# The last block of a three-stage decoder kernel in two halves of the tokens

## The chip, the cores and the metric

One Trainium2 chip, 8 cores. Each core computes one of the 8 batch elements, a sequence of 512 tokens by 256 channels; no core reads what another wrote. The metric is the device time of the slowest core in microseconds (us). All data are 32-bit floats.

## The reference

Per batch element, with x of 512 x 256:

```
x = x + mamba6(layernorm(x))          # six recurrent layers, then a layer norm with ln_w, ln_b
x = x + mlstm(layernorm(x), ctx)      # q from x, k = v = ctx; 4 heads of 64 channels
x = x + ffn(layernorm(x))             # (silu(x wg) * (x wu)) wd, 768 hidden

# mlstm, per head, s = 512 positions:
cs    = cumsum(log_sigmoid(f))                       # forget gate from [q, k, v]
log_D = cs_t - cs_s + i_s   for s <= t, else -inf    # i: input gate from [q, k, v]
m     = rowmax(log_D);  D = exp(log_D - m)
C     = (q k^T / 8) * D
h     = (C / (max(|rowsum(C)|, exp(-m)) + 1e-6)) v
out   = (h - mean(h)) * rsqrt(var(h) + 1e-6) * outnorm_scale     # over the head's 64 channels
```

## The kernel before

The program has three blocks, with a wait of all engines between them. The first loads weights and the first norm's input (x_nat, lines 85 to 213). The second runs the six recurrent layers (lines 215 to 812); it ends near 717 us. The third, from line 814 on, is what the change rewrites. In the third block each engine has its own list of instructions, written out by hand, and works through it in that order; semaphores join the lists. Tokens lie in LC = 4 chunks of P = 128 on the partitions, or channels on the partitions with 512 tokens along the free axis.

In order, the block does the following. DVE is the engine that computes norms, PE multiplies and transposes, ACT copies out of PSUM and does exponentials, POOL helps at the start.

- The recurrent layers' output xT is transposed to tokens (L1033), its statistics are taken, and x1 = centred * rstd + xb is formed (L1183). xb = x + ln_b is made on POOL (L931) from xin, which SyncE loads again from memory at the start of the block (L909).
- The second norm of x1 (L1153, L1158, L938, L940, L1164), transposed to channels by PE (L1027) and kept as qt by ACT (L953): the queries. The context is transposed likewise into ct (L1041, L949).
- Gates for all 512 tokens: two products with ct (L1050) and two with qt (L1054), then logs on ACT (L959 to L963), a running sum, ga and a running maximum on DVE (L1199 to L1210), each on 4 partitions by 512 tokens.
- Attention, head by head. max_spread (L1061) puts the running maximum on all partitions. diagonal (L1218) and head_decays (L970, L972) make D in dm. query_key (L1068) gives four blocks of keys, of 512, 384, 256 and 128 queries, in four PSUM banks. weigh (L1228) multiplies the two, attend (L1079) multiplies with v, with a column of ones for the row sum. keep_ot (L978), o_transposes (L1089) and keep_o (L982) bring the head's output back to tokens. PE sends one head of query_key ahead of attend.
- head_norm and add_head on DVE for one head at a time (L1235 to L1264), 4 chunks each, with head_rstd on ACT (L987, L989) between. The heads' order on DVE puts head_norm(h - 2) behind weigh(h).
- The third norm over x2, transposes (L1027), x2t (L1014), then the feed-forward: for each of HC = 6 chunks of 128 hidden channels gate_up (L1128) makes four products of 512 columns, tanh on ACT (L1019) and two steps on DVE (L1299, L1302) make hid, and down (L1134) follows one chunk later. The sums with x2 (L1305) are stored in two pieces (L915).

Of the kernel before, what the change touches and what calls it, by code (L numbers as in the profile page):

```python
def build(nc, x, ctx_1024, rms_w, W_in, conv_w, conv_b, W_x, W_dt, b_dt, A_log, Dp, W_out, ln_w, ln_b,
# [8 lines left out]
    ALU = mybir.AluOpType  # L10
# [23 lines left out]
    with top:  # L34
# [19 lines left out]
        GATES = F_AT + NH  # L54
        lnw = sb(top, "lnw", [P, D])
# [6 lines left out]
        with mamba:  # L62
# [22 lines left out]
            with ExitStack() as s1:  # L85
                x_nat = sb(s1, "x_nat", [P, LC, D])
# [727 lines left out]
        with ExitStack() as s3:  # L814
            HW = DH + 1
            DM = 3
            MASKED = -1.0e30
            onorm = sb(s3, "onorm", [P, D])
# [4 lines left out]
            xin = sb(s3, "xin", [P, LC, D])  # L823
# [8 lines left out]
            tok_stats = sb(s3, "tok_stats", [P, LC, 6])  # L832
            tok_mv = sb(s3, "tok_mv", [P, LC, 2])
            tok_rstd = sb(s3, "tok_rstd", [P, LC])
# [9 lines left out]
            dm = sb(s3, "dm", [P, DM, LC, L])  # L844
            ot = sb(s3, "ot", [HW, 2, L])
            osb = sb(s3, "osb", [P, NH, LC, HW])
            head_stats = sb(s3, "head_stats", [P, NH, LC, 6])
            head_mv = sb(s3, "head_mv", [P, NH, LC, 2])
            den = sb(s3, "den", [P, NH, LC])
            kk = sb(s3, "kk", [P, NH, LC])  # L850
            scaled_o = sb(s3, "scaled_o", [P, LC, D])
            gate_t = sb(s3, "gate_t", [P, 2, L])
# [3 lines left out]

            TOK_BANK, CT_BANK, Q_BANK, GATE_BANK, GE_BANK = 0, 2, 4, 6, 7
            QK_BANK, OT_BANK, O_BANK, M_BANK = 0, 4, 5, 6  # L860
            X2_BANK, DOWN_BANK, FFN_BANK, FFN_BUFS = 0, 0, 2, 3

            onorm_in, xin_in, gates_in, tail_set, neg_set = (
                sem("onorm_in"), sem("xin_in"), sem("gates_in"), sem("tail_set"), sem("neg_set"))
            xb_done, tok_tr, stats_done, mv_done, ln3_log, ln3_rstd = (
                sem("xb_done"), sem("tok_tr"), sem("stats_done"), sem("mv_done"), sem("ln3_log"), sem("ln3_rstd"))
            centred_done, x1_done, nrm_done = sem("centred_done"), sem("x1_done"), sem("nrm_done")
# [9 lines left out]
            head_stats_done, head_mv_done, scaled_o_done = (  # L877
                sem("head_stats_done"), sem("head_mv_done"), sem("scaled_o_done"))
            den_step, kk_half, kk_var, kk_log, kk_rs, kk_done = (
                sem("den_step"), sem("kk_half"), sem("kk_var"), sem("kk_log"), sem("kk_rs"), sem("kk_done"))  # L880
            x2_done, x2_tr, x2t_done = sem("x2_done"), sem("x2_tr"), sem("x2t_done")
            gate_mm, up_mm, tanh_done, silu_done, hid_done = (
                sem("gate_mm"), sem("up_mm"), sem("tanh_done"), sem("silu_done"), sem("hid_done"))
            down_mm, o_ready, stored = sem("down_mm"), sem("o_ready"), sem("stored")

            def halves(bank, j):

                return ps[:, bank + j // 2, (j % 2) * D:(j % 2 + 1) * D]

            def banks(bank):  # L890
                return ps[:, bank:bank + DC, :]

            def m_bank(h):
                return ps[:, M_BANK + h % 2, :]

            def o_bank():
                return ps[:, O_BANK, 0:LC * HW].rearrange("p (j d) -> p j d", j=LC)

            def row(h, i):

                return dm[:, h % DM, i, 0:L - i * P], ps[:, QK_BANK + i, i * P:L]

            def ffn_banks(c):
                return FFN_BANK + 2 * (c % FFN_BUFS), FFN_BANK + 2 * (c % FFN_BUFS) + 1

            with nc.Block() as block:
                @block.sync
                def _(sp):
                    sp.dma_start(xin[:], x[0].rearrange("(j p) d -> p j d", p=P)).then_inc(xin_in, 16)  # L909
                    sp.dma_start(onorm[:], outnorm_scale.partition_broadcast(P)).then_inc(onorm_in, 16)  # L910

                    for half in range(LC // 2):
                        sp.wait_ge(o_ready, 2 * (half + 1))
                        tokens = out[0, half * 2 * P:(half + 1) * 2 * P]
                        sp.dma_start(tokens.rearrange("(j p) d -> p j d", p=P), o_sb[:, 2 * half:2 * half + 2, :]).then_inc(stored, 16)  # L915
                    sp.wait_ge(stored, 16 * (LC // 2))

                @block.gpsimd
                def _(pool):

                    pool.wait_ge(gate_w_in, 32)
                    pool.tensor_tensor(gate_w[:, DC:2 * DC, :], gate_w[:, DC:2 * DC, :], gate_w[:, 2 * DC:GK, :], ALU.add).then_inc(gate_w_set, 1)
                    pool.memset(ones[:], 1.0).then_inc(tail_set, 1)
                    pool.memset(later[:], 0.0).then_inc(tail_set, 1)
                    pool.wait_ge(tail_set, 2)
                    pool.affine_select(out=later[:], in_=later[:], compare_op=ALU.is_ge, fill=MASKED, base=0,
                                       pattern=[[1, P]], channel_multiplier=-1).then_inc(tail_set, 1)
                    pool.wait_ge(ln_in, 32)
                    pool.wait_ge(xin_in, 16)
                    for j in range(LC):  # L930
                        pool.tensor_tensor(xb[:, j, :], xin[:, j, :], lnb[:], ALU.add).then_inc(xb_done, 1)  # L931

                @block.scalar
                def _(act):
                    def rstd_of(k):

                        act.wait_ge(mv_done, k)
                        act.activation(tok_rstd[:], tok_mv[:, :, 1], ACT.Ln, bias=eps[:, 0:1]).then_inc(ln3_log, 1)  # L938
                        act.wait_ge(ln3_log, k)
                        act.activation(tok_rstd[:], tok_rstd[:], ACT.Exp, scale=-0.5).then_inc(ln3_rstd, 1)  # L940
# [7 lines left out]
                    act.wait_ge(ctx_tr, 1)  # L948
                    act.activation(ct[:], banks(CT_BANK), ACT.Copy).then_inc(ctx_t_done, 1)  # L949
                    rstd_of(2)  # L950
                    for k in range(DC):
                        act.wait_ge(q_tr, k + 1)
                        act.activation(qt[:, k, :], ps[:, Q_BANK + k, :], ACT.Copy).then_inc(qt_done, 1)  # L953


                    act.wait_ge(gates_in, 32)
                    act.wait_ge(gates_mm, 1)
                    f = slice(F_AT, GATES)
                    act.activation(f_log[f], ps[f, GATE_BANK, :], ACT.Abs, bias=gate_bias[f, 1:2]).then_inc(f_abs, 1)  # L959
                    act.wait_ge(f_abs, 1)  # L960
                    act.activation(f_log[f], f_log[f], ACT.Exp, scale=-1.0).then_inc(f_exp, 1)
                    act.wait_ge(f_exp, 1)
                    act.activation(f_log[f], f_log[f], ACT.Ln, bias=1.0).then_inc(f_ln, 1)  # L963

                    def head_decays(h):


                        act.wait_ge(diag_done, LC * (h + 1))
                        for i in range(LC - 1):
                            act.activation(dm[:, h % DM, i, P:L - i * P], m_bank(h)[:, (i + 1) * P:L], ACT.Exp,  # L970
                                           bias=ga_tok[:, i, h:h + 1]).then_inc(off_done, 1)
                        act.activation(dm[:, h % DM, :, 0:P], dm[:, h % DM, :, 0:P], ACT.Exp).then_inc(decays, 1)  # L972

                    def keep_ot(h):
                        act.wait_ge(av_mm, h + 1)
                        if h >= 2:
                            act.wait_ge(o_tr, h - 1)
                        act.activation(ot[:, h % 2, :], ps[0:HW, OT_BANK, :], ACT.Copy).then_inc(ot_done, 1)  # L978

                    def keep_o(h):  # L980
                        act.wait_ge(o_tr, h + 1)
                        act.activation(osb[:, h], o_bank(), ACT.Copy).then_inc(o_done, 1)  # L982

                    def head_rstd(h):

                        act.wait_ge(kk_var, h + 1)
                        act.activation(kk[:, h], kk[:, h], ACT.Ln, bias=eps[:, 1:2]).then_inc(kk_log, 1)  # L987
                        act.wait_ge(kk_log, h + 1)
                        act.activation(kk[:, h], kk[:, h], ACT.Exp, scale=-0.5).then_inc(kk_rs, 1)  # L989

                    act.wait_ge(ga_tr, 1)
                    act.activation(ga_tok[:], ps[:, GE_BANK, 0:LC * NH].rearrange("p (j h) -> p j h", j=LC), ACT.Copy).then_inc(ga_tok_done, 1)
                    act.wait_ge(ga_tok_done, 1)
                    head_decays(0)
                    head_decays(1)
                    act.wait_ge(ge_diff, 1)
                    act.activation(ge[:], ge[:], ACT.Exp).then_inc(ge_done, 1)
                    for h in range(NH + 1):
                        if h + 2 < NH:
                            head_decays(h + 2)  # L1000
# [334 lines left out]
```

## Time and profile before

| | us |
|---|---|
| median of 3 runs | 831.21 |
| lowest, highest | 823.74, 835.41 |
| the profiled execution | 823.2 |
| its span, slowest core (6) | 821.4 |
| its span, fastest core (3) | 813.5 |

PE is busy for 83% of the span, DVE 80%, ACT 75%, POOL 73%. Nearly all of that is the second block. Times below are counted from the start of the span of the core they are read on. "PEclk" is the TensorE clock that was granted, as a share of 2.4 GHz: 0.50 is 1.2 GHz, 1.00 is 2.4 GHz. A matmul of 32-bit floats is two records of PE. The chain of waits lists, in order of time, what ended the work at each step: the start, the length, and the engine, tile and line. A row "A <-B" is work or idle time that B released.

### The profile page before, as it was taken

The numbers are of one execution on the slowest core, as the hardware profiler recorded it, in microseconds if no ns is written. First come the engines' busy times: TensorE is split into PE (matmuls) and PEld (weight loads), VectorE is DVE, ScalarE is ACT, GpSimd is POOL, SyncE is SP. The second block draws the span as 40 slices with busy tenths as digits, with TensorE's granted clock in tenths as the row PEclk, the third lists the DMA queues.
The fourth block names the chain that finished last, engine by engine and source line by source line (L and its number), as shares of the span: only waits on it lengthen the run. The fifth ranks groups of instructions, "written<-read, shape, count | busy, mean of one in ns | idle before, by whom it ended". The sixth has DMA issues, their size and how long they took to land. (4 is left out here: it accounts for less than half of the span.)

```text
span 821.4 us, 12598 instructions; the slowest of 8 cores (813.5 to 821.4 us)
## 1 busy us (share of the span) xinstructions
PE 685.5 (83%) x4004; PEld 562.8 (69%) x4004; DVE 654.3 (80%) x849; ACT 617.4 (75%) x1334; POOL 598.4 (73%) x351
## 2 busy tenths in 40 slices
PE   1759989979888898798898887988998887959688
PEld 0647778768777787687777777877787775824344
DVE  3147898998989989988989899899888899654832
ACT  3268978988979899888798898897978988423320
POOL 2069999989899898999789998989897799110000
PEclk9978899999999999998999999999989995975889
DMA  7040300401304004004021030020210300000000
GB/s 160 0 117 0 117 1 1 117 1 21 97 1 103 15 1 117 1 18 101 1 72 46 1 117 2 2 103 2 61 43 2 104 1 0 6 28 0 1 0 26
DMA packets 19332, 32.99 MB, mean 40 GB/s; under 512 B 7874, under 2 KB 12802, under 8 KB 19268
## 3 DMA queue, kind: packets, MB, share of 16 engines
q1 hardware_dynamic: 17394, 32.14, 14.5%
q8 instruction: 33, 0.54, 0.3%
q10 hardware_dynamic: 1874, 0.05, 0.1%
q14 instruction: 31, 0.25, 0.1%
HBM read 31.46 MB, written 0.72 MB: 39 GB/s over the span
## 5 line engine op out<-in xcount | busy, mean ns | idle before, releaser
L768 DVE TENSOR_TENSOR_SCAN hb<-da,hb 128x512 f32<-128x512 f32 x384 | 455.4, 1210 | 33.0 <-ACT da L476 22.6
L700 POOL TENSOR_TENSOR hb<-dx,b_all 128x1024 f32<-128x1024 f32 x192 | 449.6, 2367 | 4.0 <-PE ht L597 2.2
L476 ACT ACTIVATE da<-delta,neg_a 128x255 f32<-128x255 f32 x768 | 328.7, 468 | 33.2 <-DVE hb L768 31.5
L597 PE MATMUL ht<-ident,hb 128*128 128x128 f32 x1536 | 235.0, 284 | 39.6 <-DVE acc L782 17.3
L597 PEld LDWEIGHTS ht<-ident,hb 128*128 128x128 f32 x1536 | 186.4, 146 | 73.8 <-DVE hb L768 47.6
L782 DVE SCALAR_TENSOR_TENSOR acc<-ht,c_tok,acc 128x512 f32<-128x512 f32 x120 | 87.9, 733 | 22.6 <-PE ht L597 21.6
L722 POOL TENSOR_TENSOR acc_p<-acc_p,scaled 128x1024 f32<-128x1024 f32 x36 | 85.0, 2360 | 27.9 <-ACT scaled L510 27.9
L548 PE MATMUL fr<-sq,w_in 128*128 128x256 f32 x384 | 95.1, 387 | 10.8 <-DVE sq L748 10.7
L499 ACT ACTIVATE kept<-ht,c_tok 128x512 f32<-128x512 f32 x144 | 97.4, 677 | 8.7 <-PE ht L597 8.3
L560 PE MATMUL fr<-xs,conv_diag 128*128 128x256 f32 x384 | 90.1, 379 | 0.0
L548 PEld LDWEIGHTS fr<-sq,w_in 128*128 128x128 f32 x384 | 69.7, 193 | 21.5 <-issue 11.6
L614 PE MATMUL fr<-ident,kept 128*128 128x128 f32 x576 | 83.3, 279 | 0.0
L560 PEld LDWEIGHTS fr<-xs,conv_diag 128*128 128x128 f32 x384 | 69.0, 189 | 9.4
L614 PEld LDWEIGHTS fr<-ident,kept 128*128 128x128 f32 x576 | 69.4, 144 | 3.9 <-issue 1.4
L671 POOL TENSOR_TENSOR dx<-delta,xc 128x512 f32<-128x512 f32 x24 | 30.1, 1274 | 37.7 <-ACT delta L450 37.7
L510 ACT ACTIVATE scaled<-ht,c_tok 128x512 f32<-128x512 f32 x72 | 48.4, 672 | 0.0
L645 PE MATMUL fr<-yg,w_out 128*128 128x256 f32 x192 | 46.1, 384 | 0.4 <-DVE yg L790 0.4
L540 PE MATMUL fr<-sq,mean_mat 128*128 128x256 f32 x48 | 15.1, 442 | 27.6 <-ACT sq L413 27.6
L645 PEld LDWEIGHTS fr<-yg,w_out 128*128 128x128 f32 x192 | 34.6, 190 | 4.9 <-issue 0.6
L625 PE MATMUL fr<-xc,d_diag 128*128 128x256 f32 x96 | 31.6, 459 | 5.9 <-ACT c_tok L463 5.9
L432 ACT ACTIVATE xc<-fr 128x512 f32<-128x512 f32 x24 | 14.3, 597 | 26.3 <-PE fr L561 26.3
L540 PEld LDWEIGHTS fr<-sq,mean_mat 128*128 128x128 f32 x48 | 9.1, 211 | 31.3 <-DVE xT L796 15.6
(159 smaller groups left out, 696.5 us busy)
## 6 DMA issues: line engine op xcount, KB each, us to landing
b_all<-b_dram SPq DMA_DIRECT2D x48, 512.0 KB, 8.0
w_in<-in_L_attn_W_in SPq DMA_DIRECT2D x1, 1024.0 KB
w_int<-in_L_ffn_w_gate SPq DMA_DIRECT2D x3, 256.0 KB, 10.0
w_int<-in_L_ffn_w_up SPq DMA_DIRECT2D x3, 256.0 KB, 10.4
w_int<-in_L_ffn_w_down SPq DMA_DIRECT2D x3, 256.0 KB, 8.8
x_nat<-in_x SPq DMA_DIRECT2D x1, 512.0 KB, 3.6
w_out<-in_L_attn_W_out SPq DMA_DIRECT2D x1, 512.0 KB
v<-in_ctx SPq DMA_DIRECT2D x4, 128.0 KB, 6.1
```

Source lines behind the costliest of these rows:

```text
L476: last = act.activation(da[:, at % DA, t0, 1:], delta[:, s % 2, c, 1:], ACT.Exp, scale=neg_a[:, c, n:n + 1])
L499: act.activation(kept[:, k % KEPT, j, :], src, ACT.Copy, scale=c).then_inc(kept_done, 1)
L510: act.activation(dst, src, ACT.Copy, scale=c).then_inc(scaled_done, 1)
L548: last = pe.matmul(bank(kind, p)[:, piece, :], w_in[:, k, at:at + P], u[:, k, :], start=k == 0, stop=k == DC - 1)
L560: pe.matmul(out_, conv_diag[:, c, k, :], xs[:, c, at:at + T], start=k == 0, stop=False)
L597: last = pe.transpose(ht[:, (JB * m + j) % HT, c * P:(c + 1) * P], hb[:, m % HB, c, j * P:(j + 1) * P], ident[:])
L614: last = pe.matmul(y_bank(p)[:, i, j * P:(j + 1) * P], part[:, j, c * P:(c + 1) * P], ident[:], start=False, stop=last_part and j == JB - ...
L645: last = pe.matmul(bank("o")[:, piece, :], w_out[:, c, piece * P:(piece + 1) * P], yg[:, c, :], start=c == 0 and piece == 0, stop=c == EC ...
L700: pool.tensor_tensor(hb[:, m % HB], dx[:, s % 2], b_all[:, turn % B_SLOTS, n % BN, :].unsqueeze(1).broadcast_to([P, EC, T]), ALU.mult).the ...
L722: pool.tensor_tensor(acc_p[:], acc_p[:], scaled[:, (k - s - 1) % 2], ALU.add).then_inc(pool_added, 1)
L768: dve.tensor_tensor_scan(flat(h), flat(decays), flat(h), 0.0, ALU.mult, ALU.add).then_inc(scanned, 1)
L782: dve.scalar_tensor_tensor(sum_, h, c, sum_, ALU.mult, ALU.add).then_inc(y_added, 1)
```

## The change

The third block is rewritten for two halves of 256 tokens, b = 0 and 1, of JH = 2 chunks each.

- x_nat, the input loaded in the first block, lives to the end, and xb is made from it by two operations on POOL (add_bias) instead of four from xin. The second load of x is gone.
- The three norms are made per half (six sets of statistics instead of three), as are queries, gates, running sum and running maximum; the second half's scans start from the last column of the first half's.
- Attention runs over 8 units u = 4 b + h: the four heads of the first half, then those of the second. A first-half unit has two key blocks (256 and 128 queries), a second-half unit four (256, 256, 256, 128). query_key goes in 12 pieces over three PSUM banks and is sent two units ahead of attend. weigh takes two key blocks in one instruction. There are two halves of max_spread, ga and ge columns.
- ot is kept and transposed for two heads at a time. Head norm is made once per half for all four heads: 8 bn_stats, 8 bn_aggr, the small steps on 8 columns, then four operations on 128x512 with broadcast operands (centre_heads, add_heads) in place of 8 on 64 columns per head.
- For the second half, the inverse roots of the head norm and of the third norm are made on POOL by an add and a pow with -0.5, in place of Ln and Exp on ACT.
- The feed-forward has 12 steps of half the width: gate and up share one PSUM bank, three banks are used in turn. The first half's steps are interleaved with head norm, third norm and transposes of the second.

The order of the new lists, and the new functions that the steps below speak of:

```diff
+    def weigh(u):
+        ...
+        for part in qk_parts(u):
+            ...
+            size = T + (P if part == b else T)
+            dve.scalar_tensor_tensor(decay, ps[:, QK_BANK + n % 3, 0:size], DH ** -0.5, decay, ALU.mult, ALU.mult).then_inc(c_done, 1)
+    # vector
+    tok_stats_of(0, 1)
+    centre(0, 1)
+    first_norm(0, 1)
+    stats_of(x1_block, 0, 2)
+    tok_stats_of(1, 3)
+    normalise(x1, 0, 2, ln3_rstd, 2)
+    centre(1, 3)
+    first_norm(1, 3)
+    stats_of(x1_block, 1, 4)
+    normalise(x1, 1, 4, ln3_rstd, 4)
+    gates(0)
+    diagonal(0)
+    diagonal(1)
+    max_difference(0)
+    for u in range(UNITS):
+        weigh(u)
+        if u == 1:
+            gates(1)
+        if u + 2 < UNITS:
+            diagonal(u + 2)
+        if u == 2:
+            max_difference(1)
+        if u == 5:
+            head_stats_of(0)
+            centre_heads(0)
+        if u == 6:
+            add_heads(0, kk_rs)
+            stats_of(x2_block, 0, 5)
+    normalise(x2, 0, 5, ln3_rstd, 5)
+    hidden(0)
+    head_stats_of(1)
+    hidden(1)
+    centre_heads(1)
+    add_heads(1, kk_pow)
+    hidden(2)
+    stats_of(x2_block, 1, 6)
+    hidden(3)
+    normalise(x2, 1, 6, last_rstd, 1)
+    for n in range(4, HC):
+        hidden(n)
+    output(0)
+    for n in range(HC, HALVES * HC):
+        hidden(n)
+    output(1)
+    # tensor, from the transposed context on
+    queries(0)
+    for b in range(HALVES):
+        context_gates(b)
+    query_gates(0)
+    queries(1)
+    query_gates(1)
+    query_key(0, 0)
+    query_key(1, 0)
+    ga_columns(0)
+    max_spread(0)
+    max_spread(1)
+    query_key(2, 0)
+    for u in range(UNITS):
+        if u == 2:
+            ge_columns(0)
+            ga_columns(1)
+        if u + 2 < UNITS:
+            max_spread(u + 2)
+        attend(u)
+        if u == 3:
+            ge_columns(1)
+        until = qk_index(u, qk_parts(u)[-1]) + 4
+        while sent < min(until, QKS):
+            query_key(*order[sent])
+            sent += 1
+        if u % 2 == 0 and u:
+            o_transposes(u // 2 - 1)
+    to_channels(X2_BANKS[0], 0, 2 * JH, x2_tr)
+    o_transposes(UNITS // 2 - 1)
+    for n in range(HALVES * HC):
+        gate_up(n)
+        if n == HC - 1:
+            to_channels(X2_BANKS[1], 1, 3 * JH, x2_tr)
+        if n:
+            down(n - 1)
+    down(HALVES * HC - 1)
+    # scalar, its last part
+    keep_ot(2)
+    heads_rstd(0)
+    unit_decays(7)
+    rstd_of(5)
+    act.preload_act_table_set("exp_and_others")
+    keep_o(2)
+    keep_x2(0)
+    keep_ot(3)
+    keep_o(3)
+    for n in range(HALVES * HC):
+        gate_tanh(n)
+        if n == HC - 2:
+            keep_x2(1)
```

## Rows read from the trace of the kernel before

**Rows 1.** Spans of the cores and mean granted clock, slowest and fastest.
```profile
core 3: 813.5 us, clock 0.950
...
core 6: 821.4 us, clock 0.940
```

**Rows 2.** Windows of core 6: busy time of each engine, PEclk, DMA.
```profile
core 6: us, PE busy (x) PEld busy (x) DVE busy (x) ACT busy (x) POOL busy (x), PEclk, DMA share, GB/s
716.90:727.60 10.70, 4.84 (x44) 2.95 (x44) 7.63 (x24) 3.52 (x7) 4.36 (x8) 0.97 0.22 63
...
773.90:785.20 11.30, 2.43 (x13) 1.86 (x13) 8.82 (x53) 4.31 (x11) 0.00 (x0) 0.69 0.00 0
785.20:788.20 3.00, 3.00 (x4) 1.45 (x5) 0.00 (x0) 0.43 (x1) 0.00 (x0) 0.50 0.00 0
788.20:818.10 29.90, 29.81 (x93) 17.35 (x92) 9.06 (x15) 3.58 (x6) 0.00 (x0) 1.00 0.00 0
```

**Rows 3.** Chain of waits to the first diagonal: start, us, what.
```profile
716.94 3.71 DMA xin<-in_x
...
722.75 0.06 DVE x L1183
...
728.09 1.77 PE ps L1027 x7
...
742.98 1.14 DVE dm L1218 x4
```

**Rows 4.** Chain of waits from the attention to the feed-forward.
```profile
747.53 4.56 PE ps L1068 x8
...
753.88 4.21 PE ps L1079 x8
...
765.66 2.35 PE ps L1068 x8
...
776.66 0.07 DVE den L1235
...
778.26 0.78 DVE scaled_o L1253 x4
...
785.20 8.72 PE ps L1128 x16
...
799.08 1.73 PE ps L1134 x8
800.81 3.43 PE ps L1128 x8
```

**Rows 5.** Timeline of PE, last heads: start, us, what, idle time before.
```profile
771.24 0.47 PE L1089 MATMUL ps<-ident,ot 65*128 65x65 f32 x4 [0.68 <-ACT ot L978]
771.55 2.32 PE L1079 MATMUL ps<-dm,v 128*65 128x512 f32 x8
```

**Rows 6.** Windows of core 6 in the attention, by granted clock.
```profile
747.50:753.80 6.30, 6.30 (x17) 4.23 (x16) 3.79 (x11) 2.39 (x6) 0.00 (x0) 0.50 0.00 0
753.80:758.00 4.20, 4.20 (x9) 1.59 (x8) 0.00 (x0) 0.18 (x1) 0.00 (x0) 0.53 0.00 0
758.00:761.20 3.20, 3.20 (x10) 1.60 (x10) 1.98 (x6) 1.45 (x4) 0.00 (x0) 0.99 0.00 0
761.20:764.50 3.30, 3.30 (x10) 1.43 (x9) 2.44 (x18) 1.26 (x4) 0.00 (x0) 0.50 0.00 0
764.50:775.00 10.50, 9.13 (x42) 4.86 (x40) 8.34 (x52) 3.41 (x10) 0.00 (x0) 1.00 0.01 2
```

**Rows 7.** Groups by form, DVE, last block: count, busy us, mean ns.
```profile
L1228 DVE SCALAR_TENSOR_TENSOR dm<-ps,dm 128x512 f32<-128x512 f32 x4 | 2.8, 692 | 2.2 <-PE ps L1068 1.9 <-issue 0.3
...
L1228 DVE SCALAR_TENSOR_TENSOR dm<-ps,dm 128x384 f32<-128x384 f32 x4 | 2.2, 550 | 0.5 <-PE ps L1068 0.5
```

**Rows 8.** Groups by form, POOL, whole span.
```profile
L671 POOL TENSOR_TENSOR dx<-delta,xc 128x512 f32<-128x512 f32 x24 | 30.1, 1274 | 37.7 <-ACT delta L450 37.7
...
L709 POOL TENSOR_TENSOR hb<-hb,carry 128x8 f32<-128x8 f32 x48 | 10.5, 218 | 3.8
```

More of the change, by code:

```diff
@@ new lines, in gate_bank, with off_count, qk_index, qk_parts @@
+            def gate_bank(b):
+                return ps[:, GATE_BANK + b, 0:T]
+            def off_count(u):
+                return sum(1 if v < NH else 3 for v in range(u + 1))
+            def qk_index(u, part=0):
+                return u if u < NH else NH + 2 * (u - NH) + part
+            def qk_parts(u):
+                return range(1) if u < NH else range(2)
+            def key_row(u, i):
+                b = u // NH
+                start = max(0, i * P - b * T)
+                return start, dm[:, u % DM, i, 0:T - start]
@@ L926, in _ @@
+                    pool.wait_ge(tail_set, 3)
                     pool.affine_select(out=later[:], in_=later[:], compare_op=ALU.is_ge, fill=MASKED, base=0,
                                        pattern=[[1, P]], channel_multiplier=-1).then_inc(tail_set, 1)
[L928 to L931, printed above, removed]
+                    pool.wait_ge(kk_var, HALVES)
@@ new lines, in _ @@
+                    rstd_of(3)
+                    keep_context(1)
+                    keep_q(0)
+                    rstd_of(4)
+                    act.wait_ge(gates_in, 32)
+                    forget_gate(0)
+                    keep_q(1)
+                    keep_ga(0)
+                    unit_decays(0)
+                    unit_decays(1)
+                    exp_ge(0)
+                    unit_decays(2)
+                    forget_gate(1)
+                    keep_ge(0)
+                    keep_ot(0)
@@ new lines, in to_channels, with queries, context_gates, query_gates @@
+                        last.then_inc(done, 1)
+                    def queries(b):
+                        to_channels(Q_BANK + b, b, JH * b, q_tr)
+                    def context_gates(b):
+                        for k in range(DC):
+                            pe.wait_ge(ctx_t_done, k + 1)
+                            pe.matmul(gate_bank(b)[0:GATES], gate_w[:, DC + k, :], ct[:, k, half(b)], start=k == 0, stop=False)
+                    def query_gates(b):
+                        pe.wait_ge(qt_done, b + 1)
+                        for k in range(DC):
+                            last = pe.matmul(gate_bank(b)[0:GATES], gate_w[:, k, :], qt[:, k, half(b)], start=False, stop=k == DC - 1)
+                        last.then_inc(gates_mm, 1)
@@ new lines, in attend @@
+                    def attend(u):
+                        b, h = divmod(u, NH)
+                        g = u // 2
+                        pe.wait_ge(c_done, qk_index(u, qk_parts(u)[-1]) + 1)
+                        if u == 0:
+                            pe.wait_ge(qt_done, HALVES)
+                        elif u % 2 == 0:
+                            pe.wait_ge(ot_done, g)
+                        out_ = ps[0:HW, OT_BANK, (u % 2) * T:(u % 2 + 1) * T]
+                        rows = JH * (b + 1)
+                        for i in range(rows):
+                            start, weights = key_row(u, i)
+                            last = pe.matmul(out_[:, start:T], v1[:, i, h, :], weights, start=i == 0, stop=i == rows - 1)
+                        last.then_inc(av_mm, 1)
@@ new lines, in gate_up @@
+                    def gate_up(n):
+                        b, c = divmod(n, HC)
+                        if n < FFN_BUFS:
+                            pe.wait_ge(c_done, QKS)
+                        else:
+                            pe.wait_ge(hid_done, n - FFN_BUFS + 1)
+                        pe.wait_ge(x2t_done, b + 1)
+                        for w, at in ((wg, 0), (wu, T)):
+                            for k in range(DC):
+                                last = pe.matmul(ps[:, ffn_bank(n), at:at + T], w[:, k, c * P:(c + 1) * P], x2t[:, k, half(b)],
+                                                 start=k == 0, stop=k == DC - 1)
+                        last.then_inc(gate_mm, 1)
@@ new lines, in down @@
+                    def down(n):
+                        b, c = divmod(n, HC)
+                        pe.wait_ge(hid_done, n + 1)
+                        for j in range(JH):
+                            at = b * T + j * P
+                            last = pe.matmul(two_chunks(DOWN_BANK + b)[:, j, :], hid[:, c, at:at + P], wd[:, c, :],
+                                             start=c == 0 and j == 0, stop=c == HC - 1 and j == JH - 1)
+                        if c == HC - 1:
+                            last.then_inc(down_mm, 1)
@@ L1042, in _ @@
                                                  start=True, stop=True)
-                    last.then_inc(ctx_tr, 1)
+                        last.then_inc(ctx_tr, 1)
+                    queries(0)
                     pe.wait_ge(gate_w_set, 1)
-                    pe.wait_ge(ctx_t_done, 1)
-                    gates = ps[0:GATES, GATE_BANK, :]
-                    for k in range(DC):
-                        pe.matmul(gates, gate_w[:, DC + k, :], ct[:, k, :], start=k == 0, stop=False)
-                    to_channels(Q_BANK, 0, q_tr)
@@ L1115, in _ @@
-                    o_transposes(NH - 2)
-                    attend(NH - 1)
-                    o_transposes(NH - 1)
-                    to_channels(X2_BANK, 1, x2_tr)
-                    def gate_up(c):
-                        if c >= FFN_BUFS:
-                            pe.wait_ge(hid_done, c - FFN_BUFS + 1)
-                        for w, bank, done in ((wg, ffn_banks(c)[0], gate_mm), (wu, ffn_banks(c)[1], up_mm)):
-                            for k in range(DC):
-                                pe.wait_ge(x2t_done, k + 1)
-                                last = pe.matmul(ps[:, bank, :], w[:, k, c * P:(c + 1) * P], x2t[:, k, :], start=k == 0, stop=k == DC - 1)
-                            last.then_inc(done, 1)
@@ L1131, in down @@
-                    def down(c):
-                        pe.wait_ge(hid_done, c + 1)
-                        for j in range(LC):
-                            last = pe.matmul(halves(DOWN_BANK, j), hid[:, c, j * P:(j + 1) * P], wd[:, c, :],
-                                             start=c == 0 and j % 2 == 0, stop=c == HC - 1 and j % 2 == 1)
-                            if c == HC - 1 and j % 2:
-                                last.then_inc(down_mm, 1)
-                    gate_up(0)
-                    for c in range(1, HC):
-                        gate_up(c)
-                        down(c - 1)
@@ L1143, in _ @@
-                    down(HC - 1)
+                    query_key(2, 0)
+                    sent = 3
+                    order = [(u, part) for u in range(UNITS) for part in qk_parts(u)]
+                    for u in range(UNITS):
[13 more added lines that the diff above has]
+                            o_transposes(u // 2 - 1)
@@ L1303, in _ @@
[L1303 to L1305 removed]
+                        dve.wait_ge(head_mv_done, b + 1)
+                        dve.tensor_tensor(kk[:, j2, :], den_h, head_mv[:, j2, :, 1], ALU.mult).then_inc(kk_half, 1)
+                        dve.wait_ge(kk_half, b + 1)
+                        dve.tensor_tensor(kk[:, j2, :], den_h, kk[:, j2, :], ALU.mult).then_inc(kk_var, 1)
```

593 lines of the change are left out of this document (305 added, 288 removed).

## The prediction

> **What bounds the kernel now.** I read the spans of the cores first [rows 1]: core 6 is the slowest, 821.4 us; its profiled execution took 823.2 us, so 1.8 us lie outside the span. The diff leaves all loops over the state (up to 716.9 us) as they are and rewrites only the last block, so the windows of that block come next [rows 2]. It lasts 104.5 us. The matrix product of the feed-forward at the end is dense (PE 29.81 of 29.90 us). The 11.3 us before it hold only 2.43 us of PE and 8.82 of DVE: the head norm of the last heads, add_head and the third norm run one after the other. The first 10.7 us hold 4.84 us of PE. So of the 104.5 us there are two stretches, 22 us in all, in which PE waits; elsewhere it is busy, much of it at 0.50 of its clock. The chain of waits then shows who ends the two stretches: first the transfer of xin and the adds on POOL behind it [rows 3], then the DVE chain from the denominators to the third norm [rows 4].
>
> **What the clock does.** In the attention PE is busy without a gap from 747.5 to 761 and yet has 0.50 until 757.7 [rows 6]: spread matmuls and query-key products (747.5 to 753.8) left it at half clock, it rose to full near the end of the first attend (753.8 to 758.0), fell after a spread and a query-key at full clock, rose again after the next attend, and then held 1.00 through gaps of 0.9 us. Core 3, with the higher mean clock, has a span 7.9 us shorter [rows 1].
>
> **Prices.** A head's 1280 columns of query-key cost 4.56 us at half clock and 2.35 at full, attend 4.21 and 2.32, a spread of 512 columns 0.86 at full clock, as one of the four products in the 3.43 us of a chunk, and 1.72 at half [rows 4, 5]. The halves keep the columns: a head in the first half has 384 of them, in the second 896, a spread 256 each. So PE's work does not shrink: a unit costs 1.37 + 1.26 + 0.86 = 3.5 us cold in the first half and 3.19 + 2.95 + 0.86 = 7.0 in the second; the instructions get narrower, 384 columns on DVE cost 0.55 against 0.69 for 512 [rows 7].
>
> **Part 1, start to the first diagonal.** x_nat stays in SBUF, so add_bias(0) on POOL can start at 717 and needs about 1.3 us, as POOL's other operation on 512 elements [rows 8]. DVE then runs, at 0.42 us for a step of 256 elements (the slope of rows 7; I take 0.35 for a bn_stats of that width): stats, centre and x1 of half 0 to 720.3, its second stats to 721.3, stats of half 1 to 722.2, normalise half 0 to 722.9. Before, the first x1 stood at 722.75 [rows 3]. PE gets its first queries at 722.6 instead of 728.1 [rows 3]. Four context products, half 0's queries, both 256 wide, end at about 727.9 (3.4 us cold and then 0.85 warm). Forget gates, sums and maxima of 256 columns instead of 512 take about 3.6 us in place of 6; forget_gate(0) stands ahead of keep_q(1) on ACT, so PE's query_gates(1) waits until 729.9, which hides behind gates(0) on DVE. The first diagonal starts at about 733.0, against 742.98 [rows 3]: **-10.0 us**. A missed early add costs at most the 3.7 us of the transfer it replaces.
>
> **Part 2, first diagonal to the end of the last attend.** Before: 742.98 to 773.9, 30.9 us. After, on PE, all cold: 4 x 3.5 + 4 x 7.0 = 42.0, plus four groups of gate columns at 0.9 and four of o_transposes at 0.65, less what stands before the diagonal (two query-keys, a column group, a spread: 4.5) and the last o_transposes: 43 us. If the clock rises at the first long attend (unit 4, from about 753), the rest is no longer PE's: behind the spread of unit 7 DVE has, in its order, diagonal 0.6, head_stats_of(0) 2.5 (a head's 1.6 us for four blocks [rows 4], with eight blocks' statistics but one set of small steps), centre_heads 1.4, weigh(6) 1.24, add_heads 1.65, statistics 1.0, weigh(7) 1.24, together 9.6 us, and attend(7) waits for it. That ends attend(7) at 770.6 to 772, against 775.1 all cold. I take 773: a stretch of 40.0 us, **+9.1**. So the halves pay back nearly all of the earlier start: work that ran at full clock from 758 on runs at half clock, or waits for head norm on DVE. What was hidden before stays hidden: ACT's six exponentials a head instead of four are under half of PE's time.
>
> **Part 3, last attend to the feed-forward.** The three norms' steps of half 0 are done by then, but PE's queue still holds to_channels (0.9 cold) and o_transposes(3), which waits for keep_ot(3), and that stands behind keep_x2(0) on ACT (0.6 each). Sum: 0.9 + 0.6 + 0.6 + 0.7 = 2.8 us against 773.9 to 785.2, 11.3: **-8.5**. Note what the change does not do: no gate_up is issued before the last attend, so the feed-forward overlaps only head norm and third norm of half 1, not attention.
>
> **Part 4, the feed-forward.** Before 32.85 us (785.20 to 818.05, of which 3.0 at half clock [rows 2]). Its products are 3.43 a chunk of gate_up and 1.73 of down at full clock [rows 4], and half of each in each of 12 steps, the same 31 us. Into hidden(0..4) of half 0 the DVE order puts head_stats_of(1) 2.5 (before hidden(1)), centre and add_heads 3.0 (before hidden(2)), statistics 1.0 (before hidden(3)), normalise 0.7 (before hidden(4)). With three banks PE is two steps ahead; counting both queues step by step it waits 0.5 us in down(1) and 1.35 in down(2), and 0.5 for the second half's transposes: 35.2 us, **+2.35**. The two pow pairs on POOL are shown by no row; the nearest POOL operation in size (8 elements) is 0.22 us, one of 512 elements 1.3 [rows 8]. At 0.25 they hide (2.3 us of slack at the first, 0.6 at the second); at 1.3 they cost 2 us more. I take nothing, being nearest in size to the first.
>
> **Sum.** -10.0 + 9.1 - 8.5 + 2.35 = -7.0 us; output and store are unchanged in length. Span 821.4 - 7.0 = 814.4, execution 816.2, ratio 0.9915. The three times of before lie at 823.7, 831.2 and 835.4, so the profiled one is a low one; on the median the forecast is **824.2 us**. About 2% (16.6 us) is what a measurement of this kernel tells from no change.
>
> **Where a page and a row part.** The clock stood at half through 10 us of matmuls with 4 or 64 rows of operands and rose only in the attends [rows 6]. The Trainium skill (TensorE: Matmul & The Clock Gate, Loop structure matters more than you think) says that dense back-to-back matmuls keep the engine warm, and only waits between them cool it. By that rule the new order, with two units' products always queued, would run its attention at full clock: that is the first rival. The same section speaks against part 4, whose stalls lie between matmuls: that is the third. So far the rows side with neither in full.
>
> **Rivals.**
> 1. The attention runs at full clock almost throughout. PE then has 26 us and DVE is the bound: diagonals 4.5, weigh 7.2, the second half's gates with their waits 6, maximum differences 0.9, head norm to statistics 6.55, 25 us from the diagonal at 733.0, so attend(7) ends at about 760, the feed-forward starts warm at 762.7, takes 33.7 and the span ends 21.7 us earlier: 809.3 on the median. For it: narrower gaps than before. Against it: 747.5 to 758 at 0.50 while busy [rows 6]. Chance 0.14.
> 2. The overlap gives nothing: the early x is matched by a longer attention (43 us instead of 40) and slow stalls, POOL's among them. Span -3 to +3, about 831. Chance 0.08.
> 3. Slower: the stalls in half 0's feed-forward drop the clock, so its 15.5 us of products cost up to 31. Beyond the 1.5 us already in the sum, +14 us, net +7: 838. It decides from 7 us of half-clock feed-forward more than before. Against it: 1.00 was held through gaps of 0.9 us every 3.3 [rows 5, 6]; the new stalls are 0.5 and 1.35. Chance 0.08, of which 0.03 beyond +2%.
> 4. My sum: 0.70, itself 3 to 11 us faster.
>
> **The numbers.** Faster by over 2%: most of rival 1 (0.10) and the edge of mine, 0.12. Slower by over 2%: 0.03. Within 2%: 0.85. The range reaches from just inside rival 1 to just inside rival 3, 811 to 834 us.
>
> **What would show it.** Right: first dm on DVE 15 to 17 us after the block's first transposes instead of 26; the granted clock at 0.50 from there to unit 4; no PE work between attend(7) and gate_up but transposes, under 3 us; two PE stalls behind hidden in half 0; 34 to 36 us of feed-forward. Wrong: clock 1.00 in the first four units (rival 1), a pow on POOL over 1 us, or a feed-forward over 38 us (rival 3). The slowest core may change, as the clock differs by core.

## The result, and the profile after

| | before | after |
|---|---|---|
| median, us (19 runs each) | 834.9 | 821.0 |
| ratio of undisturbed runs | | 0.9895 [0.9848, 0.9942] |
| slowest core of the profiled execution | 821.4 | 819.2 |
| median of its eight cores | 817.7 | 812.9 |

The new kernel is 1.05% faster, and the interval ends below 1; by the bound of 2% that stands in the prediction it counts as no change. In some executions the cores of one die, or of both, run at a lower granted clock and take some per cent longer; the ratio compares the executions without this, the medians hold all of them. The forecast was a ratio of 0.9915. The spans of the profiled execution after, to be read against [rows 1]:

```profile
core 0: 819.2 us, clock 0.933
core 1: 819.1 us, clock 0.937
...
core 7: 809.1 us, clock 0.951
```

Seven cores lay between 813.5 and 820 us before. Now six lie between 809.1 and 816.0, and cores 0 and 1 stand 3 us above them. Both profiled executions can be compared in stages counted from the block's first transposes of xT. That takes out where the second block happened to end on each core. Median of the eight cores, with the lowest and highest in brackets:

| us after the first transposes | before | after | forecast, after |
|---|---|---|---|
| first diagonal | 24.1 (23.1 to 26.0) | 15.9 (14.2 to 17.1) | 16.0 |
| end of last attend | 54.4 (52.1 to 56.9) | 55.8 (54.4 to 59.3) | 56.0 |
| first gate_up | 65.8 | 57.7 | 58.8 |
| end of last down | 98.2 (95.3 to 101.0) | 93.0 (90.8 to 100.2) | 94.0 |

The forecast column adds up the prediction's terms from core 6. Where the text below gives the length of a stage, it is the median of the eight cores' own lengths, which can differ from a difference of two rows of the table. So measured, the attention, from the first diagonal to the end of the last attend, took 30.1 us before and 41.0 after (38.5 to 42.1), the feed-forward 32.4 and 34.4.

Core 7 after, in windows cut at those points, answers to [rows 2]:

```profile
core 7: us, PE busy (x) PEld busy (x) DVE busy (x) ACT busy (x) POOL busy (x), PEclk, DMA share, GB/s
731.00:769.50 38.50, 35.31 (x128) 21.64 (x127) 21.11 (x68) 15.28 (x43) 0.00 (x0) 0.69 0.00 1
769.50:771.40 1.90, 0.73 (x9) 0.49 (x7) 0.00 (x0) 1.08 (x2) 0.00 (x0) 1.00 0.00 0
771.40:805.80 34.40, 32.78 (x151) 27.21 (x149) 17.12 (x58) 5.49 (x14) 2.76 (x4) 1.00 0.02 8
736.00:755.50 19.50, 19.50 (x55) 11.90 (x55) 7.22 (x18) 6.83 (x21) 0.00 (x0) 0.50 0.00 1
```

The gap of 11.3 us between attention and feed-forward is 1.9 us. The last line is the price: 19.5 us of the attention in which PE is never idle and never above half clock ("cold" below; "warm" is full clock). The same places in the chain of waits of core 7, against [rows 3] and [rows 4]:

```profile
717.53 1.05 DVE x L1299 x2
...
727.96 1.05 PE ps L1114 x4
...
731.25 0.35 DVE dm L1343
...
752.01 3.18 PE ps L1167 x8
...
758.32 1.02 DVE head_stats L1366 x8
...
763.11 3.17 PE ps L1167 x8
...
767.78 1.73 PE ps L1167 x8
769.50 0.45 PE ps L1100 x4
...
771.11 0.46 PE ps L1180 x4
771.57 1.79 PE ps L1192 x8
```

No DMA stands in it, x1 comes from DVE 2.5 us after the start, and from 758 on DVE's head norm (L1366) stands ahead of attend(6) (L1167 at 763.11): with the clock up, PE waits for DVE. That attend then takes 3.17 us, the half-clock length, and attend(7) 1.73.

Core 0, the slowest, differs in two stretches:

```profile
core 0: us, PE busy (x) PEld busy (x) DVE busy (x) ACT busy (x) POOL busy (x), PEclk, DMA share, GB/s
...
782.00:815.00 33.00, 32.35 (x124) 26.29 (x122) 14.12 (x35) 4.33 (x11) 2.76 (x4) 0.81 0.03 8
734.00:771.00 37.00, 36.69 (x104) 21.26 (x102) 18.41 (x60) 12.62 (x39) 0.00 (x0) 0.50 0.00 1
```

Its clock rose only at 771.5, behind attend(6). Its feed-forward then ran at a granted 0.81, a third level that the feed-forward of the profile before does not hold: 38.9 us against 34.4 on core 7. That costs this execution some 3 us on the slowest core (core 5, at full clock, has 816.0).

### The profile page after: what moved, and what is told of

It reads as the page before. It is cut to its first block and busy times, and to the rows that moved or that the text cites. A ratio compares the mean times of both kernels' runs of the same rounds, so it can differ in the third digit from the quotient of the medians.

```text
span 819.2 us, 12805 instructions; the slowest of 8 cores (809.1 to 819.2 us)
## 1 busy us (share of the span) xinstructions
PE 695.8 (85%) x4100; PEld 581.3 (71%) x4100; DVE 652.5 (80%) x823; ACT 619.5 (76%) x1353; POOL 600.1 (73%) x354
## 3 DMA queue, kind: packets, MB, share of 16 engines
q1 hardware_dynamic: 16866, 31.62, 11.8%
## 5 line engine op out<-in xcount | busy, mean ns | idle before, releaser
L548 PE MATMUL fr<-sq,w_in 128*128 128x256 f32 x384 | 95.7, 389 | 10.8 <-DVE sq L748 10.7
L645 PE MATMUL fr<-yg,w_out 128*128 128x256 f32 x192 | 46.1, 384 | 0.4 <-DVE yg L790 0.4
```

Of the source, the lines that this page charges most:

```text
L548: last = pe.matmul(bank(kind, p)[:, piece, :], w_in[:, k, at:at + P], u[:, k, :], start=k == 0, stop=k == DC - 1)
L645: last = pe.matmul(bank("o")[:, piece, :], w_out[:, c, piece * P:(piece + 1) * P], yg[:, c, :], start=c == 0 and piece == 0, stop=c == EC ...
```

## Experiments

Two accounts of the attention were open. **Theory A**: the clock stays low because most of the products have few rows of operands (spreads 4, query-keys 64), however densely they follow; DVE is the next bound. **Rival B**: the pattern of waits, narrower pieces or the number of instructions holds it down, or the time lies elsewhere. The stages are those of the table above, on the eight cores of each profile.

### Query-keys with 128 rows

A copy of the queries in which the other head's rows are zero makes each query_key contract over 128 rows; the products are the same.

```diff
+ qz[rows, i, :, half(b)] <- qt[rows, :, half(b)]     # POOL, four copies, rest zero
- ct[at:at + DH, h // 2, keys], qt[at:at + DH, h // 2, queries]
+ ct[:, h // 2, keys],          qz[:, h % 2, h // 2, queries]
```

> The changed kernel, but query_key takes all 128 rows of ct and a copy of qt (qz, made by POOL) in which the other head's 64 rows are zero; same result, same columns. Theory A (the attention runs at half clock because of what its products are: 4 and 64 rows): the granted clock is 1.00 from the first units, attention is bound by DVE, last attend ends 46 to 50 us after the first transposes instead of 54 to 59, ratio to the kernel before about 0.980. Rival B (the clock follows only how closely PE is fed): the clock stays at 0.50 as in the changed kernel, the end of the last attend stays or comes up to 3 us later, since neighbouring heads' products can no longer share the array; ratio 0.990 to 0.994.

Measured: 0.9808 [0.9687, 0.9929] of before, which leaves open whether it passes 2%. Core 6:

```profile
core 6: us, PE busy (x) PEld busy (x) DVE busy (x) ACT busy (x) POOL busy (x), PEclk, DMA share, GB/s
732.60:761.00 28.40, 24.44 (x128) 16.97 (x127) 21.01 (x68) 15.15 (x43) 0.00 (x0) 1.00 0.00 1
```

The attention of this core runs at 1.00, where core 7 of the new kernel had 0.69. All eight cores have 1.00 from the first diagonal up to a wait of 2.3 us for weigh(6); on five of them, though not on this one, the clock falls behind that wait, which makes 0.94 of their attention. It takes 29.2 us in the median of the cores instead of 41.0. It also starts 0.9 us later, so the last attend ends 9.7 us earlier; the last down ends 10.7 us earlier, 0.9 of it because no core ran its feed-forward at 0.81. PE has more gaps now (24.44 of 28.40 us busy) and still the full clock, so density of instructions was not what it lacked. This is Theory A, for the query-keys: the spreads still had 4 rows.

### Spreads with 128 rows too

```diff
- neg_sel[:, h:h + 1].broadcast_to([NH, P]), gm[:, half(b)]   # 4 rows
+ neg_sel[:, h:h + 1].broadcast_to([P, P]),  gm[:, half(b)]   # 128, zero below
```

> e2 and, besides, max_spread with 128 rows (gm and neg_sel zero below their four rows), so that no product of the attention has few rows. Theory A (e2 already took what the clock can give; DVE bounds its attention): last attend ends 45 to 47 us after the first transposes, as in e2 (46.0 median), granted clock of the attention 0.94 or above. Rival B (the four-row spreads still cost clock, above all between the gates and the first units): the attention is 2 us or more shorter than in e2.

One run: 805.9 us, all cores between 799.3 and 804.1. The last attend ends 46.1 us after the start, against 46.0 with the query-keys alone: the stretch is 1.3 us shorter in the median, but it starts 1.5 us later. Core 6 and its chain of waits:

```profile
core 6: us, PE busy (x) PEld busy (x) DVE busy (x) ACT busy (x) POOL busy (x), PEclk, DMA share, GB/s
732.70:760.50 27.80, 23.18 (x128) 17.29 (x128) 21.01 (x68) 15.14 (x43) 0.00 (x0) 1.00 0.01 1
```

```profile
749.98 0.34 DVE dm L1358
...
750.39 1.02 DVE head_stats L1381 x8
...
754.58 0.56 DVE dm L1371
...
755.18 1.73 PE ps L1181 x8
...
757.58 1.17 DVE dm L1371 x2
...
758.79 1.73 PE ps L1181 x8
```

PE lost 1.3 us of work on core 6, and the last attend came no earlier: attend(6) at 755.18 waits behind diagonal, head norm and weigh on DVE, as part 2 of the prediction listed them. At full clock DVE's order sets the end.

### The same query-keys in the kernel before

> The kernel before the change, with the wide query_key of e2 only. Theory A (rows of the products decide the clock): clock 1.00 from the first or second head's query_key, the 20 us of attention at half clock shrink to 10 to 12, the end is 6 to 9 us earlier, ratio 0.990. Rival B (how closely PE is fed decides): clock and time as before, ratio 1.000.

Edit as in the first experiment, on the kernel before. Measured: 0.9894 [0.98, 0.9987]. The attention takes 26.0 us instead of 30.1, at a granted 0.83 on core 0:

```profile
core 0: us, PE busy (x) PEld busy (x) DVE busy (x) ACT busy (x) POOL busy (x), PEclk, DMA share, GB/s
737.00:763.00 26.00, 24.41 (x82) 11.92 (x81) 19.13 (x85) 11.20 (x28) 0.00 (x0) 0.83 0.01 1
763.00:774.30 11.30, 2.43 (x12) 1.86 (x12) 8.85 (x54) 4.27 (x11) 0.00 (x0) 0.65 0.00 0
774.30:806.60 32.30, 32.27 (x96) 18.65 (x96) 9.01 (x14) 4.05 (x7) 0.00 (x0) 0.97 0.00 0
```

So padding gave back 4.1 us in the order before and 11.8 in halves; with it in both, halves are still 3.2 us longer (29.2 against 26.0), although their clock is the higher. If what padding gives back is taken as the share of the clock, 7.7 us more of it and those 3.2 make up the 10.9 us by which the attention grew.

The ratio is the expected one, the stages are not: the clock was to be full from the first or second head, and the end 6 to 9 us earlier. On core 0 it fell to 0.50 at 735.6, in the spreads, and rose at 745.8, behind a whole query_key of 128 rows that took the half-clock length:

```profile
735.19 3.42 PE L1070 MATMUL ps<-gm,neg_sel 4*128 4x512 f32 x4
...
741.51 4.54 PE L1077 MATMUL ps<-qz,ct 128*128 128x512 f32 x8
```

These spreads still had 4 rows, of 512 columns; whether they hold the clock down in this order was not tried. What this order does settle: it sends the query-keys of one head at a time, so padding took no overlap of neighbouring heads away (the last section has that overlap), and the clock rose all the same. In this profile six cores, 2 to 7, ran their feed-forward at 0.81, and that hid the gain there: the last down ended at 99.1 us in the median, against 98.2. Core 4, its feed-forward:

```profile
775.40:813.00 37.60, 37.59 (x96) 21.15 (x96) 9.00 (x14) 3.97 (x7) 0.00 (x0) 0.82 0.00 0
```

### The load of x put back

```diff
+ sp.dma_start(xin[:], x[0]...).then_inc(xin_in, 16)
+ pool.wait_ge(xin_in, 16)
- xb <- x_nat + lnb
+ xb <- xin + lnb
```

> The changed kernel, but with x loaded again (xin) at the start of the last block and xb made from it, as before the change. The load took 4.9 us from issue to landing before the change, add_bias(0) 1.3 us behind it, so the first x1 moves from 2.3 us after the block's first transposes to about 6.3. Theory A (the start lies on the path): first diagonal, end of the last attend and the end all come about 4 us later than in the changed kernel, ratio to the kernel before about 0.994. Rival B (the attention's clock and DVE absorb what the start gains, as they absorbed most of the earlier diagonal): the diagonal moves 4 us, the end under 1 us, ratio 0.990.

Measured: 0.9914 [0.9843, 0.9984]; the first diagonal 19.7 us after the start instead of 15.9, and every later stage later by 3.7 to 4.7. The load holds 3.43 us of the chain of core 0:

```profile
715.14 3.43 DMA xin<-in_x
```

The 3.7 us that the prediction gave the transfer are all on the path in halves: Theory A. The ratio cannot show it, since the intervals of the two kernels overlap: by the ratio alone Rival B would not be out.

### x kept, nothing else

> The kernel before the change with x_nat kept in SBUF and used for xb, and nothing else of the change. Theory A (the start is a chain of waits): first diagonal 3 to 4 us earlier than before (24.1 us after the first transposes, median of cores), and all behind it as much earlier: last down at about 94.5 against 98.2. Rival B (the clock takes it back): last down at 97 or later.

The kernel before with x_nat in place of xin. One run: the first diagonal 22.7 us after the start instead of 24.1, the last attend 53.5 instead of 54.4, the last down 97.7 instead of 98.2. That is 1.4 where 3 to 4 were expected, and the end is where Rival B had it. The timeline of core 1, whose block starts at 715.2:

```profile
716.51 2.78 POOL L928 TENSOR_TENSOR xb<-x_nat,lnb 128x256 f32<-128x256 f32 x4
719.16 0.87 DVE L1180 SCALAR_TENSOR_TENSOR x<-centred,tok_rstd,xb 128x256 f32<-128x256 f32 x2
```

Its x1 comes 4.0 us after the start against 5.8 on core 6 before (716.9 to 722.75 [rows 3]). The adds stand behind POOL's other opening work (gate weights and constants), but nothing waits for them: DVE goes from the statistics and centring of all four chunks, which end at 719.2, into x1 without a gap. The same edit is worth 1.4 us in whole tokens and 3.8 in halves: with halved norms DVE comes to x1 earlier, 2.5 us after the start, and so an add that is ready gains more. The rest of part 1's 8.2 us was not tried by itself; what is left of the change there are the 256-column norms, gates and scans.

### No overlap of head norm and feed-forward

```diff
+ gate_up(0): pe.wait_ge(nrm_done, 4 * JH)
  normalise(x2, 0, 5, ln3_rstd, 5)
+ head_stats_of(1); centre_heads(1); add_heads(1, kk_pow)
+ stats_of(x2_block, 1, 6); normalise(x2, 1, 6, last_rstd, 1)
  hidden(0) ... hidden(5)        # without those between
```

> The changed kernel, but head norm, its adds and the third norm of the second half all stand ahead of the first hidden on DVE, and PE begins the feed-forward only behind them. Theory A (the gain is the head norm laid beside the feed-forward): the feed-forward starts 8 to 10 us later, is 2 to 3 us shorter without the waits in it, and the end is 6 to 8 us later: ratio to the kernel before 0.996 to 1.000. Rival B (the gain is the earlier start; the overlap is paid back by PE's waits in the feed-forward): end within 2 us of the changed kernel, ratio 0.990.

Measured: 1.0109 [0.9983, 1.0235] of before, the last down 12.2 us later than in the new kernel, where 6 to 8 were expected. 1.7 us of that stand there at the last attend already, before the edit bears on anything. Core 3:

```profile
core 3: us, PE busy (x) PEld busy (x) DVE busy (x) ACT busy (x) POOL busy (x), PEclk, DMA share, GB/s
771.00:783.40 12.40, 0.88 (x8) 0.51 (x6) 6.95 (x33) 1.46 (x3) 3.58 (x4) 0.65 0.00 0
783.40:818.60 35.20, 34.67 (x148) 29.10 (x148) 10.70 (x25) 5.09 (x13) 0.00 (x0) 0.93 0.02 8
```

```profile
778.90 0.17 DVE L1403 TENSOR_TENSOR kk<-kk,den 128x8 f32<-128x8 f32 x1 [1.56 <-POOL kk L959]
782.62 0.73 DVE L1276 TENSOR_SCALAR nrm<-x,tok_mv,tok_rstd 128x256 f32<-128x256 f32 x2 [1.10 <-POOL tok_rstd L963]
```

The gap is 12.4 us, 10.5 more than with the overlap, for three reasons of which the expectation had one: DVE's chain (6.95 us busy), both pow steps laid bare (waits of 1.56 and 1.10 us), and the steps between engines. After that gap the feed-forward begins at half clock (0.93 over the stretch), so with hardly a stall (PE busy for 34.67 of 35.20 us) it takes 35.3 us, 0.9 more than with them, where it was to be 2 to 3 shorter. The overlap thus keeps the clock up as well.

### Statistics of the last heads ahead of hidden(0)

```diff
  normalise(x2, 0, 5, ln3_rstd, 5)
- hidden(0)
  head_stats_of(1)
+ hidden(0)
```

> The changed kernel, but head_stats_of(1) stands ahead of hidden(0) on DVE, so that DVE does it while it waits for the first gate product, and POOL's pow (1.67 us) starts some 2 us earlier. Theory A (PE's waits in the feed-forward come from this order): the feed-forward, 34.4 us in the changed kernel, is about 33.5. Rival B (the waits come from the pow on POOL and the adds behind it, whatever the order): 34.4 as before. Time within 1.5 us of the changed kernel either way.

Measured: 0.9828 [0.9767, 0.9888]; feed-forward 33.3 us instead of 34.4 (expected 33.5). The interval overlaps that of the new kernel, so the stage shows the gain and the ratio does not. Core 0:

```profile
770.90:804.20 33.30, 32.48 (x150) 27.25 (x148) 17.21 (x58) 5.49 (x14) 2.77 (x4) 1.00 0.03 8
```

The stalls in the first half came from the order on DVE, and moving one line takes back 1.1 us of the 2.0 that the feed-forward grew.

### Together

128 rows for both products, the statistics moved, and centre_heads(0) on POOL, which is idle there.

> e3 and e5 together, and centre_heads(0) moved from DVE to POOL (two operations of 512 elements, 1.3 us each) so that DVE's part between weigh(5) and weigh(6) is 1.4 us shorter. Theory A (with the clock full, DVE bounds the attention): last attend 1.0 to 1.4 us earlier than in e2, feed-forward 33.5 us, down ends at about 80 us after the first transposes against 93.0 (median of cores) in the changed kernel and 82.3 in e2; ratio to the kernel before about 0.978. Rival B (PE, not DVE, bounds it there): last attend as in e2.

Measured: 803.6 us median, 0.9711 [0.9652, 0.9771], faster than both kernels. The attention is 0.6 us shorter than with wide products alone (45.5 against 46.1), where 1.0 to 1.4 were expected; the feed-forward 33.3. Core 6:

```profile
732.00:759.30 27.30, 23.21 (x128) 17.31 (x127) 20.48 (x66) 15.14 (x43) 2.32 (x2) 1.00 0.00 1
```

DVE lost 0.53 us of work (21.01 to 20.48), not the 1.4 of the two operations that left it. DVE and POOL in its timeline show where the rest went:

```profile
751.65 0.90 DVE L1404 TENSOR_TENSOR kk<-den,head_mv 128x8 f32<-128x8 f32 x1
752.58 0.17 DVE L1406 TENSOR_TENSOR kk<-den,kk 128x8 f32<-128x8 f32 x1
```

```profile
751.48 1.05 POOL L970 TENSOR_TENSOR scaled_o<-osb,head_mv 128x512 f32<-128x512 f32 x1 [21.67 <-DVE head_mv L1396]
```

A DVE step of 8 columns, 0.17 us elsewhere, takes 0.90 and ends at 752.55, as POOL's operation does (752.53); this is so on all eight cores. Those 0.73 us are what the move gave back: 1.4 - 0.73 = 0.67, against 0.6 measured. Not every step beside POOL pays: the two weighs that ran beside POOL's next operation took 1.16 us, as elsewhere. What makes the one step wait was not tried.

## Why the prediction was right, and where not

The ratio, the sign and the range held: -5.2 us to the last down in the median of the cores, against -7.0 by the sum on core 6. By the rows of the table that is -8.2 + 9.6 - 9.5 + 2.9, where -10.0 + 9.1 - 8.5 + 2.35 was forecast (of the 2.9, 0.9 is the two cores at 0.81). Each term was within 2 us, partly by errors that cancel.

**Part 1** said 16.0 us to the first diagonal; 15.9 were measured. The gain was forecast as 10.0 and is 8.2, because it was taken on core 6, which with 26.0 us was the latest of the eight (median 24.1). On core 6 itself the gain is 10.1. The step that failed is the choice of one core as the base. The two experiments on x show 3.8 us of it. One overlap was placed wrongly, at little cost: the chain of core 7 runs through query_gates(1) (L1114 at 727.96), which was to hide behind gates(0) on DVE, and those were done at 729.67, 0.14 us before PE took up the gate columns.

**Part 2** said 40.0 us and full clock from unit 4, with DVE the bound behind it. Measured: 39.9 by the table, 41.0 as the median of the cores' own lengths. On core 7 the clock still stands at 1.00 for the first 4.3 us, to 735.3, and is at half from there. On six cores it rises between 755.8 and 763, in units 4 and 5; on cores 0 and 3 only at 771. What the prediction missed is a second fall: on the six, PE waits 2.77 us for weigh(6), which stands behind head norm on DVE, and attend(6) then runs at half clock, 1.4 us longer.

```profile
763.11 3.17 PE L1167 MATMUL ps<-dm,v 128*65 128x256 f32 x8 [2.77 <-DVE dm L1356]
```

That the total came out right is in part luck: the value taken, 40.0, lay 1 to 2.4 us above what the DVE list alone gave, for no stated cause. (Its end of 775.1 all cold should read 776.0, by its own 733.0 and 43; and the gaps of 0.9 us that it speaks of are 0.68 in [rows 5]. Neither moves the sum.) The padded query-keys show the two causes, clock and order, at 7.7 and 3.2 us. Rival 1 needed 1.00 in the first units and is refuted by the 19.5 us at 0.50; when it was forced by 128 rows, the last attend ended 46.0 us after the start, near the 43 that the rival's own sum gives. The Trainium skill (TensorE: Matmul & The Clock Gate, Loop structure matters more than you think) has density decide; here PE was 100% busy for 19.5 us at half clock, and had the full clock when only the query-keys' rows changed. So for an attention whose query-keys have 64 rows the measurement decides against that rule.

**Part 3** said 2.8 us; 1.9 were measured. Two terms are the cause: the transposes were priced cold at 0.9 and took 0.45 (the chain at 769.50), since the clock was up by then, and the steps through the last o_transposes came to 1.6 where 1.9 were taken.

**Part 4** said 35.2 us; 34.4 were measured with full clock, 38.9 on the two cores at 0.81. Here two errors cancel. The sum starts from the 32.85 us of before, 3.0 of them at half clock, but the new feed-forward starts warm, for which the prediction has 33.7 in its rival 1. Against that, 0.7 us are missing; the largest piece is a wait that no term held, 0.52 us for the last hid before the last down. Core 7:

```profile
777.93 1.13 PE L1201 MATMUL ps<-wd,hid 128*128 128x256 f32 x4 [0.26 <-DVE hid L1415]
781.62 1.13 PE L1201 MATMUL ps<-wd,hid 128*128 128x256 f32 x4 [0.83 <-DVE hid L1415]
...
783.54 0.73 DVE L1274 TENSOR_SCALAR nrm<-x,tok_mv,tok_rstd 128x256 f32<-128x256 f32 x2 [0.34 <-POOL tok_rstd L963]
```

The two stalls are where they were forecast, in down(1) and down(2), but 0.26 and 0.83 us instead of 0.5 and 1.35. Rival 3 is out: with them the clock stays at 1.00. (Its sign, a feed-forward over 38 us, came on cores 0 and 1, but from the level of 0.81 and not from the stalls.) What failed here is the price of the pow pairs:

```profile
777.18 0.20 POOL L957 TENSOR_SCALAR kk<-kk 128x8 f32<-128x8 f32 x1 [58.21 <-DVE kk L1382]
777.46 1.67 POOL L959 TENSOR_TENSOR kk<-kk,powers 128x8 f32<-128x8 f32 x1
...
782.81 0.70 POOL L963 TENSOR_TENSOR tok_rstd<-tok_rstd,powers 128x2 f32<-128x2 f32 x1
```

A pow of 8 columns takes 1.67 us, above the upper bound of 1.3 that I had from a 512-column operation, and one of 2 columns 0.70; the add of 8 columns takes 0.20. The prediction had named a pow over 1 us as a sign of being wrong, and that sign came. The row nearest in size was the wrong nearest one: the function counts, and with it the size. It cost almost nothing: the first ends at 779.13, 0.07 us before DVE is done with the operation ahead of add_heads (779.20), and the second makes DVE wait 0.34 us.

**Not foreseen**: the third clock level. Without it the slowest core of the profiled execution would have been core 5 with 816.0, which is -5.4 us instead of -2.2.

## What to carry over

When PE is busy without gaps and its granted clock is still half, look at how many rows its products contract over: padding 64 rows to 128 with zeros brought the last attend 9.7 us forward here, where the whole restructuring had brought the end 5.2 us forward. Splitting a stage in halves brings its start forward and covers its tail, but it also moves work into the cold clock and lengthens the other engine's list; price each stretch by the clock it will run at and by the row of the engine that ends last. An overlap is worth its gap plus the cold start behind the gap (11.4 us here, of which the gap was 10.5). A pow on POOL needs a price of its own, and a step moved to POOL can slow one that stays on DVE.

## What the runs showed of the hardware

**Rows and the clock.** With query-keys of 64 rows PE stayed at 0.50 for 19.5 us (core 7, without a gap) and 37 us (core 0, busy for 36.69). With 128, half of them zeros, all eight cores had 1.00 from the first diagonal to the wait for weigh(6), with the spreads still at 4 rows. What follows that wait is not the same on every core. After 2.77 us in the new kernel the clock fell on all six cores that had it up; after 2.3 us with padded query-keys it fell on five of eight; after 2.47 us with both padded, on three. Core 0 of the last, whose attend(6) takes 2.29 us where core 6 has 1.73:

```profile
755.34 2.29 PE L1181 MATMUL ps<-dm,v 128*65 128x256 f32 x8 [2.47 <-DVE dm L1371]
```

**A level of 0.81.** It appears on pairs of cores: 0 and 1 in the feed-forward of the new kernel, 2 to 7 in that of the kernel before with wide query-keys, 6 and 7 in that of the kernel before with x kept, and in the second block (75 to 235 us) on cores 2 and 3 or 0 and 1 in two experiments. The Trainium skill (TensorE: Matmul & The Clock Gate, Part 1) tells of a peak-current limit of 13/16 for a whole die once three of its cores run dense matmuls. The level agrees (13/16 is 0.8125); that it takes a whole die does not, as cores 2 and 3 kept 1.00 beside 0 and 1 in the new kernel. What picks the pair stays open.

**Neighbouring heads overlap on PE.** Query-keys of an even and an odd head, on rows 0 to 63 and 64 to 127, run partly at the same time. From the new kernel's chain on core 7:

```profile
729.02 0.86 PE ps L1150 x8
```

These are the products of units 0 and 1, 768 columns, in 0.86 us. By [rows 4], 2.35 us for 1280 columns, they would take 1.41. With 128 rows, where no two heads can run at the same time, the same eight take 1.57 us in the timeline of core 6 against 0.93 in that of core 7 here, both at full clock. The Trainium skill (TensorEngine Tiling (Array Packing), Key Properties) says that different tiles can work in parallel, and the trace agrees. Padding to 128 rows gives this up, and in this attention the clock was worth more: 11.8 us net.
